# Perceiver layer on one core: FFN weights turned inside the latent steps, FFN order without weight work, query tiles prepared inside the cross-attention loop

## Chip, core and metric

One core of a Trainium2 chip runs the whole program. The metric is the device time of one execution in microseconds (us); a version is compared with another by the median of several runs. Engines are named as in the profile: PE (TensorE matmuls), PEld (its weight loads), DVE (VectorE), ACT (ScalarE), POOL (GpSimd) and SP (SyncE, which here only issues DMAs).

## The reference

Three blocks, each added to `x` (16 batches of 64 rows, 512 features):

```python
x = x + xattn(_layernorm(x), ctx, ctx, mask)      # 32 heads of 16, 8 KV heads, 1601 context rows
x = x + attn(_layernorm(x), Wq_down, Wq_up, ...)  # 128 heads of 4, latent 64, rope 64, out @ Wo
x = x + ffn(_layernorm(x), W0, bias0, W1, bias1)  # 512 -> 1792 -> 512

# ffn: X, W0, W1 and the hidden D are quantised and dequantised (fp8, per row and 128-chunk)
D = gelu(Xd @ W0d.T + bias0)
E = quant_dequant(D) @ W1d.T + bias1
```

## The kernel before

All three blocks work on 8 tiles of 128 rows (two batches each), kept in `X`.

**Cross-attention** (`phase_cross_attention`). Scores are made with three-term bf16 splits: queries and keys are each cut into three bf16 terms, and six products of them are stacked to 96 rows. *Before the loop*, the first block normalises all 8 tiles on DVE, cuts them into terms (L1162 to L1173, the third term of late tiles on POOL, L1119), turns them on PE (L1215, 32 transposes a tile) and evacuates them on ACT (L1187) and DVE (L1153) into `q_stackT`. POOL cuts the context of batch 0 into three parts meanwhile (`split`, L998 to L1008) and stores them.

*The loop* runs over 128 units (batch, KV head), 8 a batch, each with two halves `h`. The first 8 units are written out, the rest stand in loops of 6. Per unit and half: PE makes scores (`qk`, L1345), DVE adds the mask and takes the maximum in one instruction (`add_max`, L1446), POOL subtracts (`move`, L1258), PE transposes (`turn`, L1366), ACT takes exp (L1490), PE multiplies with the values (`pv`, L1380). At the end of a pair ACT takes the sums (`take`, L1495), PE turns them (`back`, L1394), DVE reduces (`output`, L1453). There is one buffer of scores, so the next `qk` waits for `add_max`. In the first four units of a batch POOL also splits the next batch's context, between its moves. Order on each engine is written out by hand; semaphores hold it together. SP loads the slots of keys, queries and values.

**Latent attention** (`phase_latent_attention`). 64 steps `q`, two heads each: `rope` halves (L508), `turn` of the probabilities (L534), `score` (L525), `values` (L544), `back` (L551). Beside it DVE dequantises 28 pieces of FFN weights (`weights`, two steps a piece), SP stores each piece to DRAM (L448) and loads the first 14 back into `wslots` (L452).

**FFN** (`phase_ffn`). PE's order is: heads turned and projected through `wo` (L918), 18 weight pieces turned (L893), `up` of tiles 0 and 1 (L930), the other 10 pieces turned, then per tile `up(i + 2)`, the turned hidden tile and `down(i)` (L940). ACT copies everything turned out of PSUM. DVE adds the heads, takes the norm of all 8 tiles at once, quantises x and the hidden tile, adds biases and finishes.

Of the kernel before, what the change touches and what calls it, by code (L numbers as in the profile page):

```python
# [40 lines left out]
W_FIRST = 18  # L41
WSLOTS = 14
# [17 lines left out]
FIRST_STEPS = 8  # L60

# [16 lines left out]
def build(nc, a, out):  # L78
    xattn = nc.dram_tensor("xattn_scratch", (NI, P, 2 * HD), F32).ap()
    kparts = nc.dram_tensor("kparts_scratch", (BATCH, 3, P, CTX_LEN), BF16).ap()  # L80
    wdeq = nc.dram_tensor("wdeq_scratch", (PIECES, P, PIECE * P), F32).ap()
# [3 lines left out]
    with ExitStack() as top:  # L85
# [3 lines left out]
        with ExitStack() as mid:  # L89
            heads_out = mid.enter_context(nc.sbuf_tensor("heads_out", [P, PAIRS, DM], F32))  # L90
            wslots = mid.enter_context(nc.sbuf_tensor("wslots", [P, WSLOTS, PIECE * P], F32))
            ahead = {
                "wslots": wslots,
# [3 lines left out]
                "w_early": mid.enter_context(nc.semaphore("w_early")),  # L97
# [3 lines left out]
            with ExitStack() as c:  # L101
                t = latent_tensors(nc, c)
                phase_latent_projections(nc, a, X, ident, xattn, qc_d, kc_d, t)
                phase_latent_attention(nc, a, ident, qc_d, kc_d, t, heads_out, wdeq, ahead)
            phase_ffn(nc, a, X, ident, heads_out, wdeq, ahead, out)
# [100 lines left out]
def phase_latent_projections(nc, a, X, ident, xattn, qc_d, kc_d, t):  # L206

    with ExitStack() as c:
# [11 lines left out]
        cstage = [sb(f"cstage{i}", [P, TOK]) for i in range(8)]  # L220
# [34 lines left out]
        def _(sp):  # L255
# [10 lines left out]
            for m in range(8):  # L266
                sp.wait_ge(copied_act, 2 + m + 1)
                sp.wait_ge(copied_dve, 2 + m + 1)
                keys, tile = content[m]
                dst = (kc_d if keys else qc_d)[tile * P:(tile + 1) * P]  # L270
                sp.dma_start(dst, cstage[m][:]).then_inc(content_stored, 16)
# [105 lines left out]
def phase_latent_attention(nc, a, ident, qc_d, kc_d, t, heads_out, wdeq, ahead):  # L377

    with ExitStack() as c:
# [40 lines left out]
        piece_stored, piece_chain = sem("piece_stored"), sem("piece_chain")  # L420
# [3 lines left out]
        def _(sp):  # L424
# [21 lines left out]
            def store_piece(k):  # L446
                sp.wait_ge(piece_chain, Q_STAGES * k + Q_STAGES)
                sp.dma_start(wdeq[k], wdone[:]).then_inc(piece_stored, 16)  # L448

            def fill_slot(k):  # L450
                sp.wait_ge(piece_stored, 16 * k + 16)
                sp.dma_start(ahead["wslots"][:, k, :], wdeq[k]).then_inc(ahead["w_early"], 16)  # L452

# [9 lines left out]
            for q in range(2, NPAIR):  # L463
                load(q, q % 2, False)
                k, half = divmod(q - PIECE_AT, PIECE_STEPS)
                if half == 0 and 1 <= k < PIECES - 1:
                    load_piece(k + 1)
                if half == 1 and 1 <= k <= PIECES:
                    store_piece(k - 1)
                if half == 1 and 2 <= k < WSLOTS + 2:  # L470
                    fill_slot(k - 2)
            sp.wait_ge(piece_stored, 16 * PIECES)
# [27 lines left out]
        def _(pe):  # L500
# [52 lines left out]
            def step(q, s, first=False, second=False, new=True, old=True):  # L553
# [21 lines left out]
            with pe.Fori(2, NPAIR - 1, 2) as q:  # L575
# [6 lines left out]
        def _(dve):  # L582
# [10 lines left out]
            def weights(k, j, stages):  # L593

                for stage in stages:
# [3 lines left out]
                    if stage == Q_STAGES - 1:  # L599
                        wait_count(dve, piece_stored, 16 * k)  # L600
# [78 lines left out]
        def _(act):  # L679
# [19 lines left out]
            def step(q, s, first=False, second=False, new=True, old=True):  # L699
# [11 lines left out]
                if new:  # L711
                    rope_copy(q, s, 1)

            step(0, 0, first=True)
            step(1, 1, second=True)
            with act.Fori(2, NPAIR - 1, 2) as q:
# [6 lines left out]
def phase_ffn(nc, a, X, ident, heads_out, wdeq, ahead, out):  # L723

    with ExitStack() as c:  # L725
# [5 lines left out]
        wo, b0, b1, wslots = (ahead[name] for name in ("wo", "b0", "b1", "wslots"))  # L731
        w_early, wo_in, b_in = (ahead[name] for name in ("w_early", "wo_in", "b_in"))
        w0T = sb("w0T", [P, DC, FF])
        w1T = sb("w1T", [P, FC, DM])
# [13 lines left out]
        late_in = [sem(f"late_in{i}") for i in range(WSLOTS)]  # L748
# [12 lines left out]
        LAG = 2  # L761


        turns = [("heads", i, 0) for i in range(PAIRS)] + [("weights", k, 0) for k in range(W_FIRST)]
        turns += [("x", i, 0) for i in range(LAG)] + [("weights", k, 0) for k in range(W_FIRST, PIECES)]
# [10 lines left out]
        def _(sp):  # L776
            for k in range(WSLOTS, PIECES):
                sp.wait_ge(t_ready, turned("weights", k - WSLOTS, 0))
                sp.dma_start(wslots[:, k % WSLOTS, :], wdeq[k]).then_inc(late_in[k % WSLOTS], 16)
            for i in range(PAIRS):  # L780
                sp.wait_ge(y_ready, i + 1)
                sp.dma_start(out_tiles[i], X[:, i, :]).then_inc(y_stored, 16)
            sp.wait_ge(y_stored, 16 * PAIRS)

        @block.vector
        def _(dve):
# [15 lines left out]

            def quantise_x(i):
# [16 lines left out]
            def finish(i):  # L820
                dve.wait_ge(down_ready, i + 1)
                if i >= 1:
                    dve.wait_ge(y_ready, i)
                v.tensor_tensor(y_bf[:], down_ps[i % 2][:], b1[:], ALU.add).then_inc(down_read, 1)  # L824
                dve.wait_ge(down_read, i + 1)
                v.tensor_tensor(X[:, i, :], X[:, i, :], y_bf[:], ALU.add).then_inc(y_ready, 1)  # L826

            for i in range(PAIRS):
                dve.wait_ge(wo_ready, i + 1)
                v.tensor_tensor(X[:, i, :], X[:, i, :], up_ps[i % 4][:], ALU.add).then_inc(wo_added, 1)  # L830
                dve.wait_ge(wo_added, i + 1)
                last = v.bn_stats(bn[:, i, :], X[:, i, :])  # L832
            link(last)
            layer_norm(nc, dve, link, X, (0, PAIRS), bn, mv, var, std, rstd, newt, var_ready, std_ready, 1, False)
            for i in range(LAG):
                quantise_x(i)
            dve.wait_ge(b_in, 32)
            add_bias(0)
            quantise_x(LAG)
            quantise_h(0)  # L840
            for i in range(PAIRS):
# [4 lines left out]
                if i >= 1:  # L846
                    finish(i - 1)
                if i + 1 < PAIRS:
                    quantise_h(i + 1)
            finish(PAIRS - 1)  # L850

        @block.scalar
        def _(act):
            def gelu(i):
# [5 lines left out]
            for k, (kind, i, g) in enumerate(turns):  # L860
                if (kind, i) == ("weights", 0):
                    act.wait_ge(var_ready, 1)
                    nc.scalar.activation(std[:], var[:], ACT.Sqrt).then_inc(std_ready, 1)
                if (kind, i) == ("weights", W_FIRST):
                    gelu(0)
# [3 lines left out]
                if kind in ("heads", "x"):  # L869
                    last = nc.scalar.copy(rowT[:, i % 2], src)  # L870
                elif kind == "h":
                    last = nc.scalar.copy(hT[:, 4 * g:4 * g + nb, :], src)  # L872
                elif i < W0_PIECES:
                    last = nc.scalar.copy(w0T[:, :, i * P:(i + 1) * P], src)  # L874
                else:
                    at = 0
                    while at < PIECE:
                        r, ch = divmod((i - W0_PIECES) * PIECE + at, FC)
                        m = min(PIECE - at, FC - ch)
                        last = nc.scalar.copy(w1T[:, ch:ch + m, r * P:(r + 1) * P], src[:, at:at + m, :])  # L880
                        at += m
                last.then_inc(t_copied, 1)
# [696 lines left out]
```

## Time and profile before

| what | us |
|---|---|
| median of 3 runs | 1911.43 (1910.68 to 1912.64) |
| the profiled execution, own time | 1911.09 |
| its span, first to last instruction | 1909.5 |
| mean granted clock of PE | 0.988 |
| busy: PE / DVE / ACT / POOL | 1813.8 / 1271.3 / 849.0 / 676.2 |

Cross-attention takes the span up to about 886 us, the latent block the stretch to 1631 and the FFN the rest. The profile is of one execution; busy PE is not PE at its peak, as matmuls are pipelined. A row of a timeline gives start, duration, engine, line, operation, output and input tile, shapes and count, and in brackets how long the engine was idle before and what it waited for.

### The profile page before, as it was taken

To read this page: it belongs to the slowest core of one execution; us is meant where nothing else is said; L and a number is where in the kernel's file an instruction comes from. 1 tells how busy PE (TensorE), PEld (TensorE's weight loads), DVE (VectorE), ACT (ScalarE), POOL (GpSimd) and SP (SyncE) were. 2 spreads that over 40 slices of the span, in tenths; PEclk is the share of its full clock that TensorE was granted. 3 is DMA by queue.
4 is the path that set the end of the run, shared out by engine and by line. 5 is a ranking of instruction groups with operands and counts; after the bars stand their busy time and mean duration, and the time that the engine had idled before them with its cause. 6 is when DMAs were issued, how large, how long until landed. Compare 5 with 4: busy or idle time off the path is not lost. (4 is left out here: it accounts for less than half of the span.)

```text
span 1909.5 us, 46556 instructions
## 1 busy us (share of the span) xinstructions
PE 1813.8 (95%) x16704; PEld 1155.4 (61%) x16704; DVE 1271.3 (67%) x2122; ACT 849.0 (44%) x1824; POOL 676.2 (35%) x702
## 2 busy tenths in 40 slices
PE   3799999999999999996999999999999999899998
PEld 3577767766766776774365555556565555454553
DVE  8566666666566666664377777777777775479874
ACT  5466666666666666664323233232323233241111
POOL 4677777777777777752000000000000000000000
PEclk9899999999999999998999999999999999999999
DMA  4233434443444444331412121211111110010000
GB/s 149 84 112 116 117 118 118 119 124 116 118 120 120 123 120 122 103 84 40 149 45 68 60 59 55 68 60 51 47 49 51 49 40 21 13 65 6 12 11 17
DMA packets 118316, 148.78 MB, mean 78 GB/s; under 512 B 48064, under 2 KB 80448, under 8 KB 118272
## 3 DMA queue, kind: packets, MB, share of 16 engines
q1 hardware_dynamic: 112128, 115.45, 21.0%
q0 software_dynamic: 6144, 32.79, 4.9%
q8 instruction: 21, 0.34, 0.1%
q14 instruction: 23, 0.19, 0.0%
HBM read 106.50 MB, written 35.40 MB: 74 GB/s over the span
## 5 line engine op out<-in xcount | busy, mean ns | idle before, releaser
L1446 DVE CUSTOM_DVE_ANT_0 shift<-scores,maskrow 128x1601 f32<-128x1601 f32 x256 | 467.7, 1827 | 316.5 <-PE scores L1345 316.5
L1490 ACT ACTIVATE probsT<-tring 128x512 f32<-128x512 f32 (+1 forms) x896 | 444.3, 571 | 152.6 <-PE tring L1366 135.8
L1258 POOL TENSOR_SCALAR shift<-shift,negmax 128x1601 f32<-128x1601 f32 x256 | 410.5, 1607 | 202.2 <-DVE negmax L1446 198.2
L508 PE MATMUL rope_ps<-xT,wslot 128*128 128x512 f32 x1024 | 467.7, 600 | 4.7 <-DMA wslot<-in_wq_rope 4.7
L1366 PE MATMUL tring<-ident,shift 128*128 128x128 f32 x3072 | 393.2, 278 | 10.9 <-POOL shift L1258 8.3
L1366 PEld LDWEIGHTS tring<-ident,shift 128*128 128x128 f32 x3072 | 334.6, 141 | 49.4 <-ACT probsT L1490 14.2
L508 PEld LDWEIGHTS rope_ps<-xT,wslot 128*128 128x128 f32 x1024 | 185.0, 190 | 204.0 <-issue 203.9
L489 POOL COPY vpair<-vnat 64x32 f32 (+1 forms) x256 | 53.0, 207 | 670.2 <-PE out_ps L544 616.9
L1345 PE MATMUL scores<-kslot,qslot 96*128 96x512 bf16 (+1 forms) x1024 | 218.7, 336 | 13.4 <-DVE negmax L1446 7.6
L688 ACT ACTIVATE aprobs<-aprobs 128x512 f32<-128x512 f32 x128 | 80.6, 630 | 258.4 <-DVE aprobs L618 258.4
L1380 PE MATMUL opsum<-probsT,vslot 128*17 128x256 f32 x3072 | 185.6, 380 | 0.6 <-issue 0.6
L608 DVE COPY qb<-rope_ps 64x512 f32<-64x512 f32 x128 | 88.9, 695 | 134.9 <-PE rope_ps L508 133.0
L683 ACT COPY qa<-rope_ps 64x512 f32<-64x512 f32 x128 | 74.0, 578 | 218.5 <-PE rope_ps L508 218.5
L1345 PEld LDWEIGHTS scores<-kslot,qslot 96*128 96x128 bf16 x1024 | 88.1, 97 | 98.2 <-DVE negmax L1446 20.7
L1380 PEld LDWEIGHTS opsum<-probsT,vslot 128*17 128x17 f32 x3072 | 79.6, 97 | 66.4 <-issue 15.8
L930 PE MATMUL up_ps<-w0T,rowT 128*128 128x512 f32 (+1 forms) x256 | 101.3, 542 | 2.7 <-ACT rowT L870 2.7
L1495 ACT COPY outT<-opsum 128x512 f32<-128x512 f32 x64 | 37.5, 585 | 145.7 <-PE opsum L1385 145.7
L940 PE MATMUL down_ps<-w1T,hT 128*128 128x512 f32 x224 | 99.1, 600 | 1.1 <-ACT hT L872 1.1
L618 DVE TENSOR_TENSOR aprobs<-score_ps,rmax 128x512 f32<-128x512 f32 x128 | 88.5, 692 | 5.9
L613 DVE TENSOR_REDUCE rmax<-score_ps 128x8 f32<-128x512 f32 x128 | 87.3, 682 | 5.0 <-PE score_ps L525 5.0
L525 PE MATMUL score_ps<-ka,qa 68*64 68x64 f32 x2048 | 84.7, 225 | 0.0
L534 PEld LDWEIGHTS tr_ps<-ident,aprobs 128*128 128x128 f32 x512 | 61.8, 141 | 34.3 <-issue 33.8
(152 smaller groups left out, 1947.6 us busy)
## 6 DMA issues: line engine op xcount, KB each, us to landing
kparts_scratch<-kpart POOLq DMA_DIRECT2D x48, 400.2 KB, 4.9
kslot<-kparts_scratch SPq DMA_DIRECT2D x128, 150.1 KB
wslot<-in_wq_rope SPq DMA_DIRECT2D x64, 256.0 KB, 2.6
vslot<-in_ctx_v SPq DMA_DIRECT2D x128, 110.5 KB, 2.2
kfull<-in_ctx_kT POOLq DMA_DIRECT2D x16, 800.5 KB, 8.3
kslot<-kparts_scratch SPq DMA_DIRECT2D x128, 100.1 KB
wdeq_scratch<-wdone SPq DMA_DIRECT2D x28, 256.0 KB, 2.0
wslots<-wdeq_scratch SPq DMA_DIRECT2D x28, 256.0 KB, 3.0
```

The source lines that it names most:

```text
L508: last = nc.tensor.matmul(rope_ps[half][:], wslot[s][:, ch, :], xT[:, ch, half * 512:(half + 1) * 512], start=(ch == 0), stop=(ch == DC - 1))
L608: v.tensor_copy(q_rows[1][s][ROPE:, half * 512:(half + 1) * 512], rope_ps[half][ROPE:, :]).then_inc(rope_dve[half], 1)
L613: v.tensor_reduce(rmax[h][:], score_ps[h][:], AX_X, ALU.max).then_inc(max_ready[h], 1)
L618: v.tensor_tensor(probs[h][:], score_ps[h][:], rmax[h][:].rearrange("p (a o) -> p a o", o=1).to_broadcast([P, PAIRS, SEQ]), ALU.subtract). ...
L930: last = nc.tensor.matmul(up_ps[g][:, 0:hi - lo], rowT[:, i % 2, ch, :], w0T[:, ch, lo:hi], start=(ch == 0), stop=(ch == DC - 1))
L940: last = nc.tensor.matmul(down_ps[i % 2][:], hT[:, ch, :], w1T[:, ch, :], start=(ch == 0), stop=(ch == FC - 1))
L1258: g.tensor_scalar(shift[j][:, 0:CTX_LEN], shift[j][:, 0:CTX_LEN], -1.0, negmax[:, j:j + 1], ALU.mult, ALU.add).then_inc(moved, 1)
L1345: last = nc.tensor.matmul(sc_flat[:, lo:hi], qslot[s][:, h, :], kslot[s][:, lo:hi], start=True, stop=True)
L1366: last = nc.tensor.transpose(tring[:, ring_at(k + 1, chunk), q * P:(q + 1) * P], shift[(2 * k + h) % 4][:, at:at + P], ident[:])
L1380: nc.tensor.matmul(opsum[at:at + HD + 1, lo:lo + 2 * P], vslot[s][:, tile, :], pt[:, tile, :], start=(tile < COL_TILES), stop=False)
L1446: v.tensor_tensor_reduce(out=shift[j][:, 0:CTX_LEN], in0=sc_flat[:, 0:CTX_LEN], in1=maskrow[:], scale=-1.0, scalar=3.0e38, op0=ALU.add, op ...
L1490: a.activation(dst, src, ACT.Exp).then_inc(exped, 1)
```

## The change

Three parts in one diff.

- **Queries.** Only tile 0 is prepared before the loop. The other 7 tiles are cut into 28 tasks of 128 columns (8 heads). `terms(n)` on DVE (five instructions) stands after the second `add_max` of an odd unit; PE turns the task (`turn_queries`, 8 bf16 transposes into `opsum`) in the next even unit between `qk` and the last chunks; ACT copies it (`take_queries`) between chunk 2 and chunk 3 of its exps; PE waits for that copy ahead of `back`. Four tasks lie in the first eight units, 24 in the first 12 turns of the loop, which is split in two. The context of batch 0 is split by ACT (casts) and DVE (subtractions) instead of POOL, in halves.
- **FFN weights.** PE turns each dequantised piece in a latent step, two steps after its quantising began, in `tr_ps[0]`; ACT copies it into `wT`, which stays in SBUF. The round through DRAM goes.
- **FFN order.** No weight is turned there. Norms are taken in three groups of tiles, projections of tiles 6 and 7 stand between `up(0)` and `up(1)`, the last tile is finished and stored in halves.

```diff
+            def turn_piece(k, q):
+                pe.wait_ge(piece_chain, Q_STAGES * k + Q_STAGES)
+                pe.wait_ge(pt_ready[0], q)
+                for j in range(PIECE):
+                    last = nc.tensor.transpose(tr_ps[0][:, j, :], wdone[:, j * P:(j + 1) * P], ident[:])
+                last.then_inc(piece_turned, 1)
...
+                if piece_before is not None:
+                    pe.wait_ge(piece_copied, piece_before + 1)
                 if not first and old:
                     turn(q - 1, 0)
...
                     turn(q - 1, 1)
+                if piece is not None:
+                    turn_piece(piece, q)
                 if new:
                     score(q, s)
...
+            def copy_piece(k):
+                act.wait_ge(piece_turned, k + 1)
+                dst = wT[:, bass.ds(k, 1), :].rearrange("p o (c n) -> p (o c) n", c=PIECE)
+                nc.scalar.copy(dst, tr_ps[0][:]).then_inc(piece_copied, 1)
...
-            for k in range(W_FIRST):
-                turn_weights(k)
-            pe.wait_ge(wo_added, PAIRS)
-            for i in range(LAG):
-                turn_x(i)
-                for g in range(len(spans)):
-                    up(i, g)
-            for k in range(W_FIRST, PIECES):
-                turn_weights(k)
+            turn_heads(EARLY)
+            project(EARLY - 1)
+            turn_heads(EARLY + 1)
+            turn_x(0)
+            for g in range(len(spans)):
+                up(0, g)
+                if g == 1:
+                    turn_x(1)
+            project(EARLY)
+            project(EARLY + 1)
+            for g in range(len(spans)):
+                up(1, g)
...
+            add_heads(0)
+            add_heads(1)
+            norm(0)
+            quantise_x(0)
...
+            norm(1)
+            quantise_x(LAG)
             dve.wait_ge(b_in, 32)
             add_bias(0)
-            quantise_x(LAG)
             quantise_h(0)
+            add_heads(6)
+            add_heads(7)
+            norm(2)
...
+            def turn_queries(n, pair):
+                pe.wait_ge(q_ready, n - QUARTERS + 1)
...
+                for h in range(2 * REP):
+                    last = nc.tensor.transpose(q_ps[:, h, :], q_terms[:, h].rearrange("p a d -> p (a d)"), identb[:])
+                last.then_inc(q_turned, 1)
...
+                if task is not None:
+                    turn_queries(task, pair if known(k - 3) else None)
                 if k % 2 == 0 and known(k - 1):
                     turn(i - 1, k - 1, range(TAIL, CHUNKS))
+                if task is not None:
+                    pe.wait_ge(q_evac, task - QUARTERS + 1)
                 if k % 2 == 0 and known(k - 3):
                     back(pair)
...
+            def terms(n):
...
+                v.tensor_scalar(q_norm[:], x_n, q_mean[:, bass.ds(n, 1)], q_rstd[:, bass.ds(n, 1)],
+                                ALU.subtract, ALU.mult).then_inc(q_chain, 1)
...
+                v.tensor_copy(q_terms[:, :, 0:3, :], three(norm, 3)).then_inc(q_chain, 1)
...
+                v.tensor_tensor(rest, norm, q_terms[:, :, 0, :], ALU.subtract).then_inc(q_chain, 1)
...
+                v.tensor_copy(q_terms[:, :, 3:5, :], three(rest, 2)).then_inc(q_chain, 1)
...
+                v.tensor_tensor(q_terms[:, :, 5, :], rest, q_terms[:, :, 3, :], ALU.subtract).then_inc(q_ready, 1)
...
                 if score:
                     add_max(i, k, 1)
-
+                if task is not None:
+                    terms(task)
...
+                    for k in range(FIRST_STEPS, FIRST_STEPS + STEP_UNITS):
+                        task = TASK_AT.get(k + 1) if loops.start == 0 else None
```

## Rows read from the trace of the kernel before

**Rows 1.** Windows by stage: length, busy PE, PEld, DVE, ACT, POOL, clock, DMA.

```profile
460.00:560.00 100.00, 97.80 (x1072) 70.11 (x1071) 61.49 (x79) 64.86 (x149) 75.30 (x53) 1.00 0.42 120
1240.00:1560.00 320.00, 320.00 (x3161) 189.70 (x3159) 244.90 (x538) 99.45 (x210) 24.03 (x116) 1.00 0.16 51
```

**Rows 2.** Timeline before the loop, all engines.

```profile
11.38 3.36 POOL L1005 TENSOR_TENSOR kfull<-kfull,kpart 128x800 f32<-128x800 f32 x2
13.45 1.32 DVE L1140 TENSOR_SCALAR var<-mv 128x8 f32<-128x8 f32 x1
16.71 0.57 POOL L1013 DMA_DIRECT2D kparts_scratch<-kpart  x1 [0.30 <-POOL kpart L1002]
16.86 3.83 DVE L1147 TENSOR_TENSOR rstd<-rstd,newt 128x8 f32<-128x8 f32 x1
17.30 3.36 POOL L1008 TENSOR_TENSOR kpart<-kfull,kpart 128x800 bf16<-128x800 f32 x2
32.11 1.96 PE L1215 MATMUL qtp<-identb,q_stack 128*96 128x128 bf16 x32 [1.48 <-ACT q_stackT L1187]
35.48 1.96 PE L1215 MATMUL qtp<-identb,q_stack 128*96 128x128 bf16 x32 [1.42 <-ACT q_stackT L1187]
53.88 1.83 DVE L1446 CUSTOM_DVE_ANT_0 shift<-scores,maskrow 128x1601 f32<-128x1601 f32 x1 [1.18 <-PE scores L1345]
```

**Rows 3.** Groups by line before the loop: busy us, mean ns.

```profile
L1187 ACT COPY q_stackT<-qtp 96x1024 bf16<-96x1024 bf16 x16 | 15.3, 1021 | 0.0
L1169 DVE TENSOR_TENSOR xr<-xq,q_stack 128x512 f32<-128x512 f32 x8 | 5.5, 692 | 0.3
L1162 DVE TENSOR_SCALAR xq<-X,mv,rstd 128x512 f32<-128x512 f32 x8 | 4.3, 536 | 0.0
L1165 DVE CAST q_stack<-xq 128x512 bf16<-128x512 f32 x8 | 3.4, 427 | 0.3
L1145 DVE TENSOR_TENSOR newt<-newt,var 128x8 f32<-128x8 f32 x1 | 0.2, 166 | 0.0
```

**Rows 4.** Timelines of the loop, DVE, POOL and PE.

```profile
424.29 1.83 DVE L1446 CUSTOM_DVE_ANT_0 shift<-scores,maskrow 128x1601 f32<-128x1601 f32 x1 [0.59 <-PE scores L1345]
427.99 3.37 POOL L1005 TENSOR_TENSOR kfull<-kfull,kpart 128x800 f32<-128x800 f32 x2
428.01 1.83 DVE L1446 CUSTOM_DVE_ANT_0 shift<-scores,maskrow 128x1601 f32<-128x1601 f32 x1 [1.89 <-PE scores L1345]
429.99 0.84 PE L1345 MATMUL scores<-kslot,qslot 96*128 96x512 bf16 x4
452.37 1.60 POOL L1258 TENSOR_SCALAR shift<-shift,negmax 128x1601 f32<-128x1601 f32 x1 [1.72 <-DVE negmax L1446]
454.07 1.83 DVE L1446 CUSTOM_DVE_ANT_0 shift<-scores,maskrow 128x1601 f32<-128x1601 f32 x1 [1.90 <-PE scores L1345]
```

**Rows 5.** Timeline of PE at the start of the latent steps.

```profile
937.97 8.68 PE L508 MATMUL rope_ps<-xT,wslot 128*128 128x512 f32 x16 [4.67 <-DMA wslot<-in_wq_rope]
```

**Rows 6.** Timeline of PE in a latent step.

```profile
1213.79 0.60 PE L534 MATMUL tr_ps<-ident,aprobs 128*128 128x128 f32 x4
1214.32 0.69 PE L525 MATMUL score_ps<-ka,qa 68*64 68x64 f32 x16
```

**Rows 7.** Timelines of PE and DVE in the FFN.

```profile
1658.68 7.03 PE L918 MATMUL up_ps<-wo,rowT 128*128 128x512 f32 x16
1680.99 12.29 PE L930 MATMUL up_ps<-w0T,rowT 128*128 128x512 f32 x32 [0.68 <-ACT rowT L870]
1693.32 0.42 DVE L813 TENSOR_TENSOR h_act<-up_ps,b 128x256 f32<-128x256 f32 x1 [1.03 <-PE up_ps L930]
1713.56 2.22 DVE L813 TENSOR_TENSOR h_act<-up_ps,b 128x512 f32<-128x512 f32 x4
1714.83 3.70 PE L930 MATMUL up_ps<-w0T,rowT 128*128 128x512 f32 x8 [0.18 <-ACT rowT L870]
1876.04 0.44 PE L893 MATMUL t_ps<-ident,h_deq 128*128 128x128 f32 x2 [1.42 <-ACT hT L872]
```

More of the change, by code:

```diff
@@ L712, in step @@
                     rope_copy(q, s, 1)
+                if piece is not None:
+                    copy_piece(piece)
             step(0, 0, first=True)
             step(1, 1, second=True)
-            with act.Fori(2, NPAIR - 1, 2) as q:
+            for q in range(2, TURN_AT):
+                step(q, q % 2)
+            with act.Fori(0, PIECES) as k:
+                for s in range(2):
+                    step(PIECE_STEPS * k + TURN_AT + s, s, piece=None if s else k)
+            with act.Fori(TURN_AT + PIECE_STEPS * PIECES, NPAIR - 1, 2) as q:
                 for s in range(2):
@@ L860, in _ @@
             for k, (kind, i, g) in enumerate(turns):
[L861 to L865, printed above, removed]
+                if kind == "h" and g == 0 and PAIRS - LAG <= i < PAIRS - 1:
+                    gelu(i + 1)
                 act.wait_ge(t_ready, k + 1)
@@ new lines, in evac @@
+                def evac(q):
+                    act.wait_ge(tr_ready, q + 1)
+                    nc.scalar.copy(q_stackT[:, q].rearrange("p b h s -> p h b s"),
+                                   qtp[q][:].rearrange("p h (b s) -> p h b s", b=2)).then_inc(ev_act, 1)
+                act.wait_ge(var_ready, 1)
+                nc.scalar.activation(std[:, 0:1], var[:, 0:1], ACT.Sqrt).then_inc(std_ready, 1)
+                for q in range(2):
+                    for half in range(2):
+                        cast(q, half)
@@ L1395, in back, with step @@
                 last.then_inc(back_ready, 1)
-            def step(i, k, loads, pair, first=0, last=NI):
+            def turn_queries(n, pair):
+                pe.wait_ge(q_ready, n - QUARTERS + 1)
+                if pair is None:
+                    pe.wait_ge(cleared, 1)
+                else:
+                    pe.wait_ge(outT_ready, pair + 1)
+                for h in range(2 * REP):
+                    last = nc.tensor.transpose(q_ps[:, h, :], q_terms[:, h].rearrange("p a d -> p (a d)"), identb[:])
+                last.then_inc(q_turned, 1)
+            def step(i, k, loads, pair, first=0, last=NI, task=None):
                 def known(unit):
@@ L1456, in output, with step @@
                 v.reciprocal(rinv[:], osum[:, :, HD]).then_inc(rinv_ready, 1)
-            def step(i, k, pair, score=True):
+            def step(i, k, pair, score=True, task=None):
                 if score:
@@ L1502, in norm, with step @@
                                  scale=rinv[:, h:h + 1]).then_inc(o_done, 1)
-            def step(i, k, pair, reused, first=0, last=NI):
+            def step(i, k, pair, reused, first=0, last=NI, task=None):
                 def known(unit):
@@ L1515, in step @@
                     if known(k - 1):
-                        for chunk in range(CHUNKS):
+                        for chunk in range(TAIL):
+                            exp(i - 1, k - 1, chunk)
+                    if task is not None:
+                        take_queries(task)
+                    if known(k - 1):
+                        for chunk in range(TAIL, CHUNKS):
                             exp(i - 1, k - 1, chunk)
```

518 lines of the change are left out of this document (278 added, 240 removed).

## The prediction

> **What bounds the kernel now.** I read the stage windows first. In the cross-attention loop TensorE is busy 97.8 of 100 us and in the latent steps 320 of 320 [rows 1]. So whatever is put on PE there is paid in full, and whatever holds another engine back costs nothing until PE has to wait for it. GpSimd, which the change does not relieve in the loop, is busy 75 of 100 us, and VectorE 61 [rows 1]. The chain of waits ends in the FFN: it is all PE there, apart from the weight turns and the norm. Then I read the timelines of four places: the preparation before the first scores, one batch of the loop, one latent step, and the FFN.
>
> **What the loop's idle time looks like.** A unit pair takes 12.6 us. DVE ends the second `add_max` of an odd unit at 424.29 + 1.83 = 426.12 and starts the next at 428.01 [rows 4]: a hole of 1.9 us, and it is here that `terms` is put. PE's next scores (429.99) start as soon as that `add_max` gives its maximum (428.01 + 1.83 = 429.84) [rows 4], so the slack behind the hole is about 0.1 us.
>
> **Part A, queries in the loop, on DVE.** One `terms` is five instructions. By the 512-column rows and the 8-column row [rows 3] (0.54, 0.43, 0.69 and 0.17 us, interpolated by columns) I estimate 0.26 + 0.37 + 0.30 + 0.30 + 0.30, with five gaps of 0.03: 1.68 us. Alone it fits the hole. It is not alone: GpSimd is at work there.
>
> The trace shows what happens then. Before the loop three DVE instructions on 8 columns, which take 0.17 us undisturbed [rows 3], met a GpSimd instruction that reads SBUF. The one at 13.45 took 1.32 us and ended at 14.77, as GpSimd's pair of 11.38 ended (14.74). The one at 16.86 took 3.83 us and ended at 20.69, when GpSimd's pair of 17.30 ended (20.66) [rows 2]; a third behaves like the first. One is a TENSOR_SCALAR, two are TENSOR_TENSOR: the kinds that `terms` is made of. The one of 16.86 came while GpSimd issued a DMA (16.71) and was not let in between that and the next two instructions. DVE's other work in the loop reads PSUM and shows nothing of this.
>
> So I count `terms` as held until GpSimd has run out of work, plus 1.68 us. GpSimd runs out because its next `move` waits for DVE.
> - Units 1 and 3 of a batch: behind the moves stand two halves of a split. In unit 1 they end at 427.99 + 3.37 = 431.36; `terms` ends at 433.04, and the `add_max` that started at 428.01 is 5.03 us late [rows 4]. Unit 3 repeats this with the other half of the split, so I take 5.03 again.
> - Units 5 and 7: only one `move` stands there (452.37). The hole before the `add_max` of 454.07 begins at 454.07 - 1.89 = 452.18, so the first instruction slips in and ends at 452.46; the other four wait for the move: 452.46 + 1.60 + 1.36 = 455.42, against 454.07 [rows 4]: 1.35 us.
>
> In the loop the 24 tasks fall after units 9, 11, 15, 17, 21, 23 and so on, six on each of the four places: 12 x 5.03 + 12 x 1.35 = 76.6. The three in the first eight units (after 1, 3 and 5) meet the same work: 5.0 + 5.0 + 1.4 = 11.4. Sum 88.0. Bounds: 0 (nothing contends) and 88 + 28 x 1.6 (each one meets one more move) = 133. I take 88, since all three rows of the kind waited. PE has nothing to put into the hole: behind `add_max` stand the scores, behind these all of its queue, and GpSimd's moves too.
>
> The Trainium skill, SBUF — State Buffer, section "Who interferes with whom", says that a DVE instruction with two SBUF inputs contends with a GpSimd one that reads SBUF, that copies, casts and tensor_scalar do so in a two-port mode, and that whichever starts first has the shared pair for the whole instruction. The three rows agree. By it the two casts would wait as well, and DVE could get in between two GpSimd instructions; taking turns, five against three, they would end at the same 433.0, so the sum would not change. It also infers that a tensor_tensor does not wait for a DMA's descriptors; the row of 16.86 did wait there, and the measurement decides.
>
> **The clock.** A PE that idles loses clock. After 4.67 us of idle the first 16 matmuls of the latent steps took 8.68 us; 16 of the same shape in the FFN take 7.03 [rows 5, 7]: 1.65 us. The twelve stalls of 5 us are like it: 12 x 1.65 = 19.8; bounds 0 and 28 x 1.65 = 46. The short stalls I leave out.
>
> **Part A, on PE and ACT.** A task adds 8 bf16 transposes, 1.96 / 32 x 8 = 0.49 us [rows 2], and one copy on ACT, 1.02 us [rows 3], ahead of the last four exps of the unit. PE's `back` and the last chunk's transposes wait for ACT. Between 0.49 (hidden) and 1.51 (nothing hidden) per task I take 0.76, nearer the lower, as two chunks of transposes lie between. 24 x 0.76 = 18.2 (11.8 to 36); the first four lie in PE's own waits of the run-up. SP's new wait for the copy lies at least 16 units ahead of need: nothing; if late, the scores' slot load would be.
>
> **Part A, before the loop.** The first `add_max` starts at 53.88. Tile follows tile there every 35.48 - 32.11 = 3.37 us [rows 2]; seven of eight tiles leave: 23.6. The split of the first batch goes from GpSimd to ACT and DVE, so the three holds above go (1.32, 3.83 and the third taken like the shorter, less 0.17 each: 6.0). DVE gets four subtractions of 800 columns, 0.69 x 800/512 = 1.1 each [rows 3]: 4.3; and `terms(4)`, 1.7, stands ahead of the first `add_max`. 23.6 + 6.0 - 4.3 - 1.7 = 23.6; I take 23. Bounds: 12 (if the holds' end was hidden behind the slot loads, and these now wait one tile's time, 3.4, and ACT's casts for the context) and 27 (if the subtractions lie in DVE's waits for X). The DMAs that change queue (two context halves, three stores) go in front of SP's slot loads, which need them anyway.
>
> **Part B, weights turned in the latent steps.** PE does four transposes more in 28 of 64 steps; four take 0.60 by themselves and 0.53 to the start of the next instruction (1213.79 to 1214.32) [rows 6], of which some 0.1 is the next one's wait for the copied `rope`. PE has no idle time, so 28 x 0.47 = 13.0 on the path (28 x 0.43 = 12.0 to 28 x 0.60 = 16.8). Their waits are met: the dequantised piece is written one step earlier, and ACT empties tr_ps during the second half of `rope`. ACT's own copy of the piece lies in its idle time; if that cover went, the next step's `turn` would wait for it. SP loses 56 DMA issues, which nothing waits for: nothing gained.
>
> **Part C, the FFN.** Up to the last projections (1658.68) PE's order is nearly the same. Then: turn x 0.6, wait 0.68, `up(0)` 12.0, a turn 0.4, two projections 6.9, `up(1)` 12.0 [rows 7]: 1691.4. DVE comes later. Now it needs 20.2 us from the last bias of tile 0 (1693.32) to the first of tile 1 (1713.56) [rows 7]: quantise_x with the gelu beside it, and quantise_h. After, quantise_x (5.9) has moved ahead; the gelu stands alone (2.0, estimated from ACT's 1.02 for 1024 columns [rows 3]), and two adds with statistics and the norm of the last two tiles follow, 4 x 0.72 + 1.9 (estimate from the 0.69 and 0.17 rows [rows 3]): 21.1. The last bias of tile 0 then starts at 1673.9, the first of tile 1 at 1695.0, and `up(2, 0)` at 1695.9, not 1714.83: -18.9. If that stretch were hidden, `up(2, 0)` would start at 1691.9. Later tiles run as now, PE-bound. Before the second last `down` the gelu stands ahead, so the idle 1.42 [rows 7] goes; two half stores at the end give some 0.6 (half a 0.69 add, twice). Sum -21 (-16 if PE reads the strided weights 2% more slowly, -25 with the stretch hidden).
>
> **Sum.** 88.0 + 19.8 + 18.2 - 23 + 13.0 - 21 = +95.0. The profiled span of 1909.5 becomes 2004.5; with the 1.6 around it (1911.09) 2006. That run stands 0.3 under the median of 1911.43.
>
> **Rivals.**
> 1. *Nothing contends.* `terms` fits the hole. Then -23 + 18.2 + 13 - 21 = -12.8: 1898, faster. For it speaks that `terms` needs less than the hole; against it, three rows of three. It decides if the hold is under 12.8 / 28 = 0.46 us per task. Chance 0.2.
> 2. *DVE gets in at the first boundary and keeps its turn.* It waits for the rest of one move only (0.3) and pushes GpSimd back by 1.7 us; in units 1 to 3 GpSimd has no slack, so 14 x 1.35 = 19 come back through the moves: about 1917. The row of 16.86 speaks against it, since it passed a boundary and did not get in. Chance 0.15.
> 3. *The preparation hardly shortens,* since the slot loads set its end: gain 12 in place of 23, with contention: 2017. Chance 0.05.
>
> The forecast has 0.6; its own range is 1975 to 2030 (no clock loss 1986; PE's upper price 2024). The range 1895 to 2025 leaves out the lower part of rival 1 and the forecast's top, about 2 in 10. About 0.2% (3.8 us) is what a measurement here tells from no change. Faster: rival 1 and a quarter of rival 2, 0.24; same 0.03; slower 0.73.
>
> **What would show it.** The five DVE instructions of `terms` have a spread of durations, some of 1.6 us and more, and end with a GpSimd instruction; PE's scores wait some 12 times 5 us for negmax; the granted clock falls up to unit 80 and is 1.0 after it. The first `add_max` starts near 30; latent steps with a piece last 0.43 to 0.6 us longer; the FFN is 21 us shorter. If all five run at their 0.2 to 0.4 us, the forecast is wrong and rival 1 holds.

## The result and the profile after

The changed kernel takes 1989.39 us (median of 4 runs, 1988.65 to 1990.14) against 1911.06 (1910.34 to 1912.64) before: ratio 1.0409, 95% interval 1.0391 to 1.0427, slower by 78.3 us. The forecast was 2006, or +95.0. The profiled execution spans 1987.1 us at a mean granted clock of 0.968.

I cut each span at three instructions: DVE's first `add_max`, PE's first `rope` matmul, PE's first turn of the heads. The starts of these three and the span itself give the table (us). The second stage holds, besides the loop, the latent block's first projections (some 50 us).

| stage | before | after | difference | forecast |
|---|---|---|---|---|
| up to the first `add_max` | 53.88 | 29.52 | -24.4 | -23 |
| from there to the first `rope` (the loop) | 884.1 | 993.3 | +109.2 | +126.0 |
| latent steps | 693.6 | 706.9 | +13.3 | +13.0 |
| FFN | 278.0 | 257.4 | -20.6 | -21 |

So three stages came out as summed, and the loop lost less than I had summed.

**One task after unit 1.** These are the timelines of the kernel after, first DVE, then POOL, then PE; they answer to [rows 4].

```profile
478.17 1.83 DVE L1535 CUSTOM_DVE_ANT_0 shift<-scores,maskrow 128x1601 f32<-128x1601 f32 x1 [0.58 <-PE scores L1418]
...
479.92 0.53 DVE L1550 TENSOR_SCALAR q_norm<-X,q_mean,q_rstd 128x128 f32 x1
480.48 1.67 DVE L1554 CAST q_terms<-q_norm 128x384 bf16<-128x384 f32 x1
482.19 1.68 DVE L1556 TENSOR_TENSOR q_rest<-q_norm,q_terms 128x128 f32<-128x128 f32 x1
483.90 1.67 DVE L1558 CAST q_terms<-q_rest 128x256 bf16<-128x256 f32 x1
485.61 0.29 DVE L1560 TENSOR_TENSOR q_terms<-q_rest,q_terms 128x128 bf16<-128x128 f32 x1
485.96 1.83 DVE L1535 CUSTOM_DVE_ANT_0 shift<-scores,maskrow 128x1601 f32<-128x1601 f32 x1
...
478.74 3.20 POOL L1331 TENSOR_SCALAR shift<-shift,negmax 128x1601 f32<-128x1601 f32 x2
481.90 3.52 POOL L1056 TENSOR_TENSOR kfull<-kfull,kpart 128x800 f32<-128x800 f32 x2
...
480.88 0.85 PE L1418 MATMUL scores<-kslot,qslot 96*128 96x512 bf16 x4
481.56 2.47 PE L1439 MATMUL tring<-ident,shift 128*128 128x128 f32 x20
487.85 1.52 PE L1418 MATMUL scores<-kslot,qslot 96*128 96x512 bf16 x4 [3.81 <-DVE negmax L1535]
489.17 1.07 PE L1478 MATMUL opsum<-identb,q_terms 128*96 128x128 bf16 x8
```

Read the ends of DVE's and POOL's instructions side by side. The first DVE instruction (479.92) slips in behind POOL's first `move` of the two, which ends at 480.34. The cast of 480.48 ends at 482.15, just behind POOL's second `move` (481.94); the subtraction of 482.19 ends at 483.87, behind the first half of the split; the cast of 483.90 ends at 485.57, behind the second half (485.42). Each of these three DVE instructions waits for exactly one POOL instruction and then has its turn. When POOL has run out, only the last subtraction is left. The `add_max` of 485.96 comes 4.1 us after the hole of 1.9 us has ended (479.92 + 1.9 = 481.8), and PE waits 3.81 us. Behind the wait PE's four score matmuls take 1.52 us in place of 0.85, and the eight transposes 1.07 in place of 0.62: it runs at half clock for a while. Its granted clock is 0.50 (1.2 GHz) from 487.85 to 490.2 us and 1.00 (2.4 GHz) again from 492 us on.

**One task after unit 5 or 7,** DVE and PE of the kernel after:

```profile
452.82 0.34 DVE L1550 TENSOR_SCALAR q_norm<-X,q_mean,q_rstd 128x128 f32 x1
453.20 1.71 DVE L1554 CAST q_terms<-q_norm 128x384 bf16<-128x384 f32 x1
454.95 0.29 DVE L1556 TENSOR_TENSOR q_rest<-q_norm,q_terms 128x128 f32<-128x128 f32 x1
...
455.96 1.83 DVE L1535 CUSTOM_DVE_ANT_0 shift<-scores,maskrow 128x1601 f32<-128x1601 f32 x1
...
457.85 0.85 PE L1418 MATMUL scores<-kslot,qslot 96*128 96x512 bf16 x4 [0.92 <-DVE negmax L1535]
458.54 0.62 PE L1478 MATMUL opsum<-identb,q_terms 128*96 128x128 bf16 x8
...
460.65 0.66 PE L1439 MATMUL tring<-ident,shift 128*128 128x128 f32 x4 [0.39 <-ACT probsT L1608]
```

One `move` stands here (453.10 to 454.71), one instruction is held, `add_max` is 1.2 us late, PE waits 0.92 and keeps its clock (0.85 and 0.62). The last row is the price of ACT's copy. In the loop, nine of the twelve waits after units 5 and 7 are 0.91 or 0.92 us long. The other three are 1.86 to 1.88: after unit 7 of three of the batches POOL also adds a tile to `X` (L1337, 1.38 us), which holds a second DVE instruction for 1.25 us.

**The sum of the loop's waits,** from the table of PE's waits (us in total, times, longest), and the window that answers to the first of [rows 1], with one more over the tasks' whole stretch:

```profile
PE scores L1418 <- DVE negmax L1535: 71.7, 30, 3.8
```

```profile
60.00:640.00 580.00, 509.63 (x5292) 370.14 (x5285) 405.01 (x501) 330.26 (x730) 359.10 (x248) 0.94 0.35 98
460.00:560.00 100.00, 86.59 (x878) 62.85 (x877) 69.38 (x83) 56.58 (x126) 60.74 (x41) 0.93 0.32 88
```

PE is busy 86.6 of 100 us instead of 97.8, at a granted clock of 0.93 instead of 1.00. Behind unit 80, where no task is left, the clock is 1.00 again (660 to 960 us).

**The other stages.** Timelines of the kernel after: the first `add_max` (against 53.88 in [rows 2]), the start of the latent steps (against [rows 5]), a latent step with a piece (against [rows 6]), and the FFN (against [rows 7]).

```profile
28.02 0.21 DVE L1550 TENSOR_SCALAR q_norm<-X,q_mean,q_rstd 128x128 f32<-128x128 f32 x1
28.27 0.36 DVE L1554 CAST q_terms<-q_norm 128x384 bf16<-128x384 f32 x1
...
29.52 1.82 DVE L1535 CUSTOM_DVE_ANT_0 shift<-scores,maskrow 128x1601 f32<-128x1601 f32 x1
...
1022.85 9.17 PE L498 MATMUL rope_ps<-xT,wslot 128*128 128x512 f32 x16 [4.64 <-DMA wslot<-in_wq_rope]
...
1227.13 0.60 PE L524 MATMUL tr_ps<-ident,aprobs 128*128 128x128 f32 x4
1227.56 0.60 PE L548 MATMUL tr_ps<-ident,wdone 128*128 128x128 f32 x4
1228.09 0.69 PE L515 MATMUL score_ps<-ka,qa 68*64 68x64 f32 x16
...
1792.27 6.74 PE L973 MATMUL up_ps<-wT,rowT 128*128 128x512 f32 x8 [2.81 <-DVE h_act L850]
...
1799.27 3.60 PE L973 MATMUL up_ps<-wT,rowT 128*128 128x512 f32 x8
```

The first two rows show what `terms` takes with POOL idle: 0.21 and 0.36 us here, 1.6 for all five. In the latent step of the rows the score starts 0.96 us after the turn of the probabilities (1227.13 to 1228.09), against 0.53 in [rows 6]: the piece costs 0.43. 28 of them are 12.0 of the table's +13.3; where the other 1.3 lie is not shown. In the FFN `up(2, 0)` still waits 2.81 us for a bias, and PE pays 6.74 us instead of 3.60 behind it.

### The profile page after: what moved, and what is told of

The parts are those of the page before. It is cut to its first block and busy times, and to the rows that moved or that the text cites. A ratio compares the mean times of both kernels' runs of the same rounds, so it can differ in the third digit from the quotient of the medians.

```text
span 1987.1 us, 47049 instructions
## 1 busy us (share of the span) xinstructions
PE 1844.3 (93%) x16732; PEld 1186.5 (60%) x16732; DVE 1369.7 (69%) x2246; ACT 857.7 (43%) x1824; POOL 661.0 (33%) x686
## 3 DMA queue, kind: packets, MB, share of 16 engines
q1 hardware_dynamic: 104912, 102.82, 18.9%
## 5 line engine op out<-in xcount | busy, mean ns | idle before, releaser
L1439 PE MATMUL tring<-ident,shift 128*128 128x128 f32 x3072 | 410.3, 285 | 11.5 <-POOL shift L1331 4.6
L1439 PEld LDWEIGHTS tring<-ident,shift 128*128 128x128 f32 x3072 | 349.0, 145 | 53.0 <-ACT probsT L1608 22.7
L1418 PE MATMUL scores<-kslot,qslot 96*128 96x512 bf16 (+1 forms) x1024 | 227.2, 346 | 85.2 <-DVE negmax L1535 71.7
L973 PE MATMUL up_ps<-wT,rowT 128*128 128x512 f32 (+1 forms) x256 | 104.4, 555 | 4.7 <-DVE h_act L850 2.8
L985 PE MATMUL down_ps<-wT,hT 128*128 128x512 f32 (+1 forms) x252 | 97.7, 545 | 1.4 <-ACT hT L920 1.4
```

Source lines behind the costliest of these rows:

```text
L973: last = nc.tensor.matmul(up_ps[g][:, 0:hi - lo], rowT[:, i % 2, ch, :], wT[:, lo // P:hi // P, ch * P:(ch + 1) * P], start=(ch == 0), sto ...
L985: last = nc.tensor.matmul(down_ps[(i + k) % 2][:, cols], hT[:, ch, :], w1T[:, ch, cols.start // P:cols.stop // P, :], start=(ch == 0), sto ...
L1418: last = nc.tensor.matmul(sc_flat[:, lo:hi], qslot[s][:, h, :], kslot[s][:, lo:hi], start=True, stop=True)
L1439: last = nc.tensor.transpose(tring[:, ring_at(k + 1, chunk), q * P:(q + 1) * P], shift[(2 * k + h) % 4][:, at:at + P], ident[:])
```

## The experiments

The theory: most of the loop's loss is DVE and POOL taking turns, and the price of a task is set by what POOL has queued at its place. Rivals: PE's inserted transposes and ACT's copy set the loss; every task costs the same wherever it stands.

**1. The old cross-attention with the new latent steps and FFN.**

```diff
-def phase_cross_attention(...)   # of the kernel after
+def phase_cross_attention(...)   # of the kernel before
```

> Cross-attention as in the kernel before (all eight query tiles prepared ahead of its loop), latent steps and FFN as in the kernel after. In the traces the first rope matmul of the latent stage comes 84.9 us later after the change than before it (1022.85 against 937.97), and from there to the end the kernel after is 7.3 us shorter. Theory (the three parts are independent, the loss is all in the cross-attention): 1911.4 - 7.3, about 1904 us, between 1901 and 1908. Rival (the later stages are shorter only because something of them was done or loaded earlier in the longer loop): 1911 us or more.

Measured 1901.33 us, ratio to before 0.9944 (0.9927 to 0.9960), 10.5 under before. Its stages: first `add_max` 55.0, loop 884.0, latent 706.7, FFN 255.7. The parts are independent; all of the loss is in the cross-attention.

**2. The tasks on GpSimd.**

```diff
-            terms(task)                  # DVE, behind add_max of an odd unit
+                    if u in (4, 6):      # POOL, behind its second move
+                        terms(2 * b + 5 + u // 2)
```

> The kernel after with one thing changed: the five operations on a query tile are done in the loop by GpSimd, in its own queue behind the second move of units 4 and 6 of a batch, where it has no split and 2.9 to 3.3 us of idle time; the three of the run-up stay on VectorE. So that a task has a fixed unit of its batch, the loop bodies of TensorE, VectorE and ScalarE span 24 units instead of 6, and GpSimd's is written out. TensorE's eight transposes and ScalarE's copy stay. Theory (most of the loop's +109 us is VectorE and GpSimd taking turns): what is left is the insertion, the run-up and little clock, 1906 us, between 1898 and 1920. Rival 1 (the inserted transposes and copies on a full TensorE set the loss): no change, 1970 us or more. Rival 2 (GpSimd's own five operations take over 3 us and push its next move back by about 1 us): about 1930 us.

Measured 1919.68 us, 69.7 under the kernel after: the first rival is out, since the transposes and copies are all still there. The time lies at the upper end of the theory, and PE's waits show why (columns as above; "issue" is a wait that the profile gives no releaser):

```profile
PE scores L1446 <- DVE negmax L1563: 15.9, 19, 3.6
...
PE tring L1467 <- ACT probsT L1634: 9.5, 25, 0.4
PE scores L1446 <- issue: 8.3, 3, 2.8
```

The 71.7 us for negmax became 15.9. The 8.3 us of issue are new, at the starts of the long loop bodies; run 5 prices them.

**3. The tasks on VectorE, but always after units 5 and 7.**

```diff
-        TASK_AT = {FIRST_STEPS + 2: FIRST_TASKS, FIRST_STEPS + 4: FIRST_TASKS + 1}
+        TASK_AT = {k: FIRST_TASKS + n for n, k in enumerate((8, 14, 16, 22, 24, 30))}
```

> The kernel after with the five operations on VectorE, but always after units 5 and 7 of a batch, where GpSimd has only its two moves (in the kernel after half of them stand after units 1 and 3, where splits stand as well); loop bodies of 24 units. Theory (price by what GpSimd has queued there: TensorE waits 3.7 to 3.8 us after units 1 and 3, 0.9 us after units 5 and 7): 12 places x 2.85 us and some 17 us of clock less, about 1938 us, between 1928 and 1952. Rival (every task costs the same, by its own operations and the transposes): 1985 to 1992 us.

Measured 1957.66 us, 31.7 under the kernel after and 6 above the expected range, which had missed the long bodies (13.1 us, run 5). The rival is out: the place decides.

**4. An eighth of the turn.**

```diff
-                for h in range(2 * REP):
+                for h in range(1):
                     last = nc.tensor.transpose(q_ps[:, h, :], ...)
```

> The kernel after with TensorE's turn of a query tile cut from eight transposes to one and ScalarE's copy to an eighth of its columns, 28 times; what is scored from the third batch on are the queries of the first two, which are read in their place (that part of the computation is left out). VectorE's five operations and all waits stay. Theory (the insertion is a term of its own beside the contention: 28 x 7/8 of 0.62 us and a little of the copy's 1.01 us): 15 us less, about 1974 us, between 1968 and 1982. Rival 1 (the turn lies in time in which TensorE waits for VectorE anyway): 1987 to 1990 us. Rival 2 (the insertion is the main loss): under 1930 us.

Measured 1967.19 us, 22.2 less, more than the expected 15 and just beyond the theory's range. PE's wait for negmax is the same (73.0 us against 71.7), so what went is the turn and the copy themselves. I had reckoned 0.62 us a turn; behind the long waits it takes 1.07. Half of the 28 at each, seven eighths of it: 14 x (1.07 + 0.62) x 7/8 = 20.7, and the 4.1 us in which PE waited for ACT's probsT are gone as well. That is 24.8, some 2.6 more than measured. In the profiles the loop is 22.3 us shorter, of which PE's busy time makes 18.7 (888.5 to 869.8) and its idle time 3.6.

**5. Control: long loop bodies alone.**

```diff
-STEP_UNITS = 6
+STEP_UNITS = 24
```

> The kernel after with every task in its place, but the loop bodies of TensorE, VectorE and ScalarE span 24 units instead of 6: the control for the two runs with long bodies. In their traces TensorE sits 8.3 and 8.6 us at three starts of a body in which it waits for nothing that the profile shows. If that is the price of a long body: 1989.4 + 8.5, about 1998 us (1994 to 2002), and the runs with long bodies are to be read 8.5 us lower. Rival: those gaps only take over time that TensorE would have waited elsewhere: 1987 to 1992 us.

Measured 2002.54 us, 13.1 over the kernel after and just above the expected range. The three issue gaps make 8.0 us of it. In the profiles PE's busy time in the loop grows as well, by 8.1 us (888.5 to 896.6) for the same instructions, at a clock of 0.94 instead of 0.95; the profiled execution is the slowest of this run's four. If runs 2 and 3 paid the same price, they would be 1906.6 and 1944.6 us without it. From these, as estimates: 24 tasks on DVE after units 5 and 7 cost (1944.6 - 1906.6) / 24 = 1.6 us each more than on POOL, and moving twelve of them to units 1 and 3 costs (1989.4 - 1944.6) / 12 = 3.7 more, so 5.3 there.

**6. The FFN's order.**

```diff
-            add_heads(6); add_heads(7); norm(2)
             for i in range(PAIRS):
                 if i + 1 < PAIRS:
                     add_bias(i + 1)
+                if i == 0:
+                    add_heads(6); add_heads(7); norm(2)
```

> The kernel with the old cross-attention (1901.33 us) and one change in the FFN: VectorE adds the bias of the second tile before it adds heads 6 and 7 and takes their norm, and ScalarE's root of that norm stands behind the first copy of h. In the trace of the kernel after TensorE waits 2.81 us there for that bias and the eight matmuls behind the wait take 6.74 us instead of 3.60. Theory (both are given back): about 1895.5 us, between 1893 and 1898. Rival (another wait for ScalarE or VectorE takes its place): 1900 us or more.

Measured 1897.12 us (1896.04 to 1899.79), 4.2 under run 1; its FFN is 251.8 us against 255.7. The wait is gone and the eight matmuls are back at full clock, as PE's timelines of run 1, on which this run builds, and of this run show:

```profile
1708.24 5.11 PE L973 MATMUL up_ps<-wT,rowT 128*128 128x512 f32 x8 [2.77 <-DVE h_act L850]
```

```profile
1702.83 3.70 PE L975 MATMUL up_ps<-wT,rowT 128*128 128x512 f32 x8 [0.24 <-ACT rowT L921]
```

That is 2.5 of wait and 1.4 of clock, 3.9 us, and all of it reaches the end. The expected 5.8 came from the kernel after, where the same matmuls took 6.74 us behind a wait of 2.81: the price behind a wait of one length is not fixed.

**7. All tasks on GpSimd, short bodies.**

```diff
-STEP_UNITS, FIRST_STEPS = 24, 8       # tasks 4 to 7 on DVE
+STEP_UNITS, FIRST_STEPS = 6, 14       # all 28 on POOL: two ahead of its first move, 26 in units 4 to 7
+q_termsets = [... for i in range(3)]  # three buffers of terms
```

> All 28 tasks of the loop on GpSimd, none on VectorE: the first two ahead of its first move, the others one to a unit behind the second move of units 4 to 7 of a batch; short bodies of 6 units again, with a run-up of 14 units instead of 8, and three buffers for the terms (VectorE's add_max, TensorE's transposes and ScalarE's copies as in the kernel after). Theory (price of a task without turn-taking is its transposes and its copy, some 0.9 us): the run with GpSimd's tasks in long bodies, 1919.7, less 9 us for the long bodies and some 10 us for the three run-up tasks that VectorE still did: about 1900 us, between 1893 and 1907. That would be no better than all tiles prepared ahead of the loop (1901.33 us): 28 x 0.9 us against the 24.4 us by which the prologue is shorter. Rival (GpSimd's tasks push its moves back, or the long bodies cost nothing): 1910 us or more.

Measured 1893.90 us (1889.30 to 1896.32), ratio to before 0.9900 (0.9884 to 0.9917). No turn-taking is left: PE waits 5.8 us for negmax in all, less than before the change (7.6). POOL's timeline shows one task:

```profile
450.09 1.61 POOL L1346 TENSOR_SCALAR shift<-shift,negmax 128x1601 f32<-128x1601 f32 x1 [1.37 <-DVE negmax L1578]
451.69 0.80 POOL L1366 TENSOR_SCALAR q_norm<-X,q_mean,q_rstd 128x128 f32<-128x128 f32 x1
452.55 0.50 POOL L1370 CAST q_terms<-q_norm 128x384 bf16<-128x384 f32 x1
...
454.11 0.43 POOL L1376 TENSOR_TENSOR q_terms<-q_rest,q_terms 128x128 bf16<-128x128 f32 x1
454.52 1.61 POOL L1346 TENSOR_SCALAR shift<-shift,negmax 128x1601 f32<-128x1601 f32 x1
```

POOL needs 2.8 us for the five operations where DVE undisturbed needs 1.6, but in a place where it has nothing else to do. The loop is 899.9 us long, 15.9 over before: that is the price of the tasks when nothing contends, some 0.6 us each.

**8. The same with the FFN order of run 6.**

> The run before (all tasks on GpSimd, short bodies) with the FFN order of the run with that alone: the two edits lie in stages far apart and should add up, about 5.8 us under the run before it, some 1894 us (1887 to 1901). Rival (the sum is less than the parts): within 2 us of the better of the two.

Measured 1889.65 us (1884.84 to 1891.68), ratio to before 0.9889 (0.9873 to 0.9906): the fastest version, 22.0 us under the kernel before by the medians and 99.7 under the kernel after. The two edits add up (4.25 here, 4.2 there; four runs of one kernel spread by 7 us here, so a closer agreement than that is chance). Its loop is 896.3 us.

**9. Three operations in place of five.**

```diff
-                v.tensor_copy(q_terms[:, :, 0:3, :], three(norm, 3))
+                v.tensor_copy(q_terms[:], three(norm, NTERM))
                 v.tensor_tensor(rest, norm, q_terms[:, :, 0, :], ALU.subtract)
-                v.tensor_copy(q_terms[:, :, 3:5, :], three(rest, 2))
-                v.tensor_tensor(q_terms[:, :, 5, :], rest, q_terms[:, :, 3, :], ALU.subtract)
```

> The kernel after with three operations per task on VectorE in place of five: norm, one cast that fills all six places of a head, one subtraction whose result nobody reads (the second and third parts of the queries are left out). GpSimd, TensorE and ScalarE do all they do in the kernel after. Theory (turns, one VectorE operation for one GpSimd operation): after units 1 and 3 the add_max comes some 2 us late in place of 4.1, after units 5 and 7 some 0.6 us earlier than now, and with a third of the clock loss gone the time is about 1948 us, between 1935 and 1958. Rival (VectorE is held until GpSimd has run out of work, however many operations wait): the two operations of 0.29 us less, 24 x 0.6, about 1974 us or more.

Measured 1934.16 us, 55.2 under the kernel after, 0.8 below the theory's range and 40 from the rival. DVE's timeline of this run, a task after unit 1 or 3, and POOL's row beside it:

```profile
499.09 0.34 DVE L1550 TENSOR_SCALAR q_norm<-X,q_mean,q_rstd 128x128 f32 x1
499.47 1.92 DVE L1554 CAST q_terms<-q_norm 128x768 bf16<-128x768 f32 x1
501.42 1.68 DVE L1556 TENSOR_TENSOR q_rest<-q_norm,q_terms 128x128 f32<-128x128 f32 x1
503.02 1.81 DVE L1535 CUSTOM_DVE_ANT_0 shift<-scores,maskrow 128x1601 f32<-128x1601 f32 x1
...
500.93 3.74 POOL L1056 TENSOR_TENSOR kfull<-kfull,kpart 128x800 f32<-128x800 f32 x2
```

Two held instructions instead of three, and `add_max` is 2.0 us late. It starts at 503.02, while POOL's split runs on to 504.67: DVE pays per instruction, not until POOL is empty. PE's wait and clock in this run:

```profile
PE scores L1418 <- DVE negmax L1535: 37.3, 30, 2.1
```

```profile
60.00:640.00 580.00, 534.42 (x5810) 383.98 (x5802) 406.62 (x488) 363.04 (x807) 399.56 (x273) 0.99 0.38 108
```

The wait fell by 34.4 us, the time by 55.2. PE's busy time in the loop fell by 26.3 us (888.5 to 862.2) for the same instructions, and that is the clock: 0.99 in place of 0.94 over the same stretch. Against it, PE waits 5.3 us more for ACT (9.4 against 4.1). I had expected a third of the clock's loss back; it was most of it.

**10. ScalarE's copy in two halves** (on top of run 8).

```diff
-                    take_queries(task)              # eight heads, ahead of the tail's exp
+                    take_queries(task, 0)           # four heads
+                    ...                             # two exps
+                    take_queries(task, 1)           # the other four
```

> The fastest version so far (tasks on GpSimd, short bodies, FFN order) with ScalarE's copy of a turned task in two halves, one ahead of the tail's exp and one two exps later. In the trace of that version TensorE waits for ScalarE's probsT 10.0 us in all, mostly 0.39 us behind the copy. Theory (a half delays each exp by half as much, and the three buffers between the two engines take that up): 4 to 9 us less, about 1883 us (1880 to 1887). Rival (ScalarE is without a gap there, so the second half is waited for all the same): 1888 to 1891 us.

Measured 1892.43 us (1891.31 to 1894.71): no gain over run 8's 1889.65, even 1.4 us above the rival's range. PE's waits of run 8, then of run 10:

```profile
PE tring L1484 <- ACT probsT L1625: 9.9, 27, 0.4
```

```profile
PE opsum L1512 <- ACT q_stackT L1635: 7.8, 26, 0.3
```

The wait has changed its name, not gone: `back` now waits for the second half. The theory is out, and the wait is what the rival said.

## Why the prediction came out as it did

| step | forecast | measured | how |
|---|---|---|---|
| PE held by `terms` | +88.0 | +65.9 | wait for negmax, 71.7 (after) less 5.8 (run 7) |
| clock | +19.8 | +31.7 to +34.6 | PE's busy time in the loop, 888.5, less 856.8 (run 7) and 853.9 (run 8) |
| inserted transposes and copies | +18.2 | +12.2 to +15.9 | loops of runs 8 and 7 less 884.1 |
| before the loop | -23 | -24.4 | first `add_max` |
| weight turns in the latent steps | +13.0 | +13.3 | stage |
| FFN | -21 | -20.6 | stage |

The first three rows add up to some 4 us more than the loop's +109.2, mainly because in the kernel after PE waits 5.9 us less for ACT's copies than in run 7 (4.1 against 10.0).

- **The mechanism** of the largest term was right: `terms` alone fits the hole (1.6 us of 1.9), and with POOL at work it does not. Rival 1 (nothing contends, 1898) did not happen in this change; run 7 comes to that time, 1893.9, by taking the tasks off DVE. Rivals 2 and 3 did not happen: DVE got in at a boundary, as rival 2 had it, but did not keep its turn, and the preparation did shorten.
- **The step that missed** is the one that counted `terms` "as held until GpSimd has run out of work, plus 1.68 us". It rested on the row of 16.86 in [rows 2], where DVE did not get in behind a DMA issue. Why not is open: runs 1 and 6, with the old preparation, show the same 3.83 us there, and nothing separates the DMA issue from the two instructions behind it. In the loop DVE and POOL take turns, so by the time POOL has run out three of the held four are done, and what follows is one operation of 0.3 us, not five. Each place after units 1 and 3 holds `add_max` some 4.1 us instead of 5.03; PE waits 3.7 to 3.8. After units 5 and 7 it waits 0.92 instead of 1.35, and 1.87 at the three places where the forecast had overlooked POOL's add to `X`.
- The prediction said that turns would end at the same time as the hold. They don't: the first slips in behind a move that was already running, three are held, and one is left behind POOL's last, as the timeline of 479.92 to 485.96 shows; run 9 shows that the count of DVE's instructions sets the delay. The Trainium skill, SBUF — State Buffer, section "Who interferes with whom", says that copies and casts can contend too and that the port pair which DVE and GpSimd share is held for one whole instruction; the trace agrees: the casts took 1.67 to 1.71 us, against 0.29 to 0.36 undisturbed.
- **The clock** was sized too low. I had priced it by one stall of 4.67 us, 1.65 for each. The same PE instructions keep PE busy longer when it runs at half clock. These are the windows of the whole loop, of the kernel before, the kernel after, run 7 and run 9, in this order (columns as in [rows 1]):

```profile
53.88:937.97 884.09, 841.67 (x8829) 595.00 (x8829) 526.76 (x690) 548.47 (x1243) 604.07 (x430) 0.98 0.38 112
```

```profile
29.52:1022.85 993.33, 888.50 (x9052) 634.03 (x9053) 645.80 (x826) 574.41 (x1272) 607.43 (x430) 0.95 0.35 100
```

```profile
31.91:931.86 899.95, 856.78 (x9053) 608.63 (x9053) 526.79 (x690) 572.34 (x1272) 674.64 (x568) 0.98 0.37 110
```

```profile
31.31:968.71 937.40, 862.16 (x9052) 610.37 (x9053) 614.68 (x772) 573.22 (x1272) 611.25 (x430) 0.99 0.37 106
```

In run 9, with waits of at most 2.1 us, PE is busy 5 to 8 us longer than in runs 7 and 8; in the kernel after 32 to 35, or 2.4 to 2.7 us for each of the thirteen waits of 3.6 us and more, if all is charged to them.

- **The total came nearer than its terms.** The hold was 22 us too high, the insertion 2 to 6 too high and the clock 12 to 15 too low. These partly cancel, and that part of the closeness is luck.
- **Place by place**, with clock: 5.3 us after units 1 and 3 against 5.03 + 1.65 forecast, 1.6 after units 5 and 7 against 1.35. The three of the run-up cost 12.7 (run 2 less 13.1, against run 7) against 11.4. All three rest on taking run 5's 13.1 off runs 2 and 3.
- **The insertion** is near its lower bound, 11.8: 0.4 to 0.6 us for a task, the transposes and little else when PE is at full clock. Its two measured values come from the same cross-attention in two executions (runs 8 and 7).
- **The FFN's** sum is right by misses that cancel. `up(2, 0)` starts 20.7 us earlier in its stage, not 18.9; by the rows the last bias of tile 0 would start at 1672.3 to 1672.7, where the working has 1673.9. It had PE waiting at this place (1691.4 to 1695.9), as PE did for 2.81 us, but put nothing for the slow matmuls behind that wait, 3.0 us; what follows gained 2.9 where it had 2.0. In the latent steps 28 x 0.47 is 13.2, not 13.0; a piece takes 0.43.
- **Before the loop**: -24.4 in the profiled execution. The first `add_max` of the runs with the new preparation lies between 28.5 and 32.3, so this step moves by up to 3.8 us from run to run.
- **Why there was little to gain**: 24 us less of preparation against 14 us of insertion leaves 10 us, with no turn-taking at all. Run 7 is 7.4 us under run 1.

## What to carry to other kernels

A wait hole of a busy engine is only as long as it is for an instruction that needs nothing shared: before moving work there, list what the neighbour on the shared port has queued at that place, and count one of the neighbour's instructions for each of one's own that it holds. Either make few, long instructions, or give the work to the neighbour itself where it idles. And work that is moved from a slow preparation into a loop bound by TensorE pays its TensorE part in full: price that first, since it caps the gain even if all else is hidden.

## What the runs showed of the hardware

- DVE and POOL alternate one instruction for one, with both queues full: DVE's 0.29 to 0.36 us become 1.67 to 1.71. Casts with a repeated input are held like subtractions. POOL loses little by it: the two half splits took 3.52 us instead of 3.37.
- PE behind a wait of 3.81 us runs four score matmuls in 1.52 us instead of 0.85. Of the thirteen waits of 3.6 us and more in the kernel after, nine are followed by 1.48 to 1.52 us, three by 1.02 to 1.27 and one by 0.85. Of the three of 1.9 us in its loop one is followed by 1.18 and two by 0.85, and all of 0.92 by 0.85. Over the tasks' stretch the granted clock is 0.94 there and 0.99 in run 9, whose waits in that stretch are at most 1.83 us.
- Loop bodies four times as long (24 units instead of 6, on PE, DVE and ACT) cost 13.1 us though they run the same instructions; at three starts of a body PE idles 8.0 us in all. The instruction queue's row, of the kernel after and of run 5 (packets, MB, share):

```profile
q8 instruction: 29, 0.48, 0.1%
```

```profile
q8 instruction: 99, 1.62, 0.3%
```
